# Eight of 32 shuffle blocks a channel copied by ScalarE instead of the DMA queue

## The edit

Of the 16 blocks in a group, the four with j = i keep their partitions. The queue no longer moves them; ScalarE copies them, group 1 of the channel before ahead of the second sigmoids, and group 0 of the present channel between `swap_high` and the source cast. A semaphore for each group (`kept_in`) tells TensorE and VectorE of the copies, and the queue's counts go from 256 to 192 a channel.

```diff
-    MOVES = 16
+    MOVED = 16 * 12
...
+        kept_in = [sem(f"kept_in{g}") for g in range(2)]
...
             def shuffle(n, g, groups):
                 for i in groups:
-                    for j in range(4):
+                    for j in (j for j in range(4) if j != i):
                         sp.dma_start(sigT[g][j * STACK:(j + 1) * STACK, i, :, :, :],
                                      turned[g][i * STACK:(i + 1) * STACK, j, :, :, :]).then_inc(shuffled[g], 16)
...
             def onto_sources(n, g, p):
 
-                pe.wait_ge(shuffled[g], 256 * n + 256)
+                pe.wait_ge(shuffled[g], MOVED * n + MOVED)
+                pe.wait_ge(kept_in[g], n + 1)
...
+            def keep_in(n, g):
+
+                act.wait_ge(turn_ready, 8 * n + 4 * (g + 1))
+                for i in range(4):
+                    rows = slice(i * STACK, (i + 1) * STACK)
+                    ins = act.copy(sigT[g][rows, i, :, :, :], turned[g][rows, i, :, :, :])
+                ins.then_inc(kept_in[g], 1)
...
                 sigmoids(n, 0)
                 if not first(n):
                     high_targets(n - 1)
+                    keep_in(n - 1, 1)
                     high_sources(n - 1, 0)
...
                 if not final(n):
                     swap_high(n + 1, 1 - p)
+                keep_in(n, 0)
                 if not first(n):
                     high_sources(n - 1, 1)
...
             channels(act, body)
+            keep_in(CHANNELS - 1, 1)
             high_targets(CHANNELS - 1)
...
                 if j % 2 == 0 and s == 0 and not first(n):
 
-                    dve.wait_ge(shuffled[g], 256 * n)
+                    dve.wait_ge(shuffled[g], MOVED * n)
+                    dve.wait_ge(kept_in[g], n)
```

## The program it belongs to

```python
qz_u = qz @ ternary_factor_u.T * SCALE      # (b, s, C * R), then to (b, C, s, R)
qz_v = qz @ ternary_factor_v.T * SCALE
message_F = jnp.einsum('bcsr,bctr->bcst', qz_u, qz_v)
qh = jax.nn.sigmoid(message_F / REG_H)
qh_v1 = jnp.einsum('bcst,bctr->bcsr', qh, qz_v)
qh_v2 = jnp.einsum('bcst,bcsr->bctr', qh, qz_u)
...
message_G = (qh_v1 @ ternary_factor_u + qh_v2 @ ternary_factor_v) * SCALE
```

## Baseline

| what | value |
|---|---|
| median of 3 runs | 2976.5 us (2971.67 to 2976.64) |
| the profiled execution's own time | 2979.55 us |
| its span | 2977.7 us |
| TensorE busy (share of the span) | 2705.4 us (91%) |
| VectorE busy | 1762.3 us (59%) |
| ScalarE busy | 1602.9 us (54%) |
| queue with the direct DMAs | 51.4% of 16 engines' span |
| waits of 1500 to 2400 us: TensorE's weight loads for shuffled blocks | 1.5 us, 2 times, longest 1.0 us |
| waits of 2620 to 2720 us: the same | 8.8 us, 2 times, longest 7.0 us |

### Its profile

The page is one execution under the profiler, slowest core; times in us unless marked ns, Lnnn a source line. Parts: engine busy times, 40 slices in busy tenths (PEclk is TensorE's granted clock), DMA queues, the critical chain, the costliest instruction groups (busy, mean ns, idle before and its releaser), DMA issues. The chain is left out here.

```text
span 2977.7 us, 53202 instructions
## 1 busy us (share of the span) xinstructions
PE 2705.4 (91%) x18770; PEld 1701.6 (57%) x18770; DVE 1762.3 (59%) x3418; ACT 1602.9 (54%) x2674; POOL 807.7 (27%) x1176
## 2 busy tenths in 40 slices
PE   5999999996379979999999999999999999974897
PEld 3555555664368845555555555555555555543786
DVE  7777677774357755555655555555555555544466
ACT  2666656656434455555555555565565555534343
POOL 4142423222355311111111111122121222213532
PEclk8999999998589989999999999999999999996998
DMA  5500000002224368888788787777777788864222
GB/s 104 79 15 15 15 15 8 15 15 72 64 91 129 98 146 189 189 189 188 194 188 188 185 189 184 184 185 177 182 187 172 183 194 191 192 164 163 56 76 86
DMA packets 196858, 383.94 MB, mean 129 GB/s; under 512 B 45377, under 2 KB 109002, under 8 KB 195242
## 3 DMA queue, kind: packets, MB, share of 16 engines
q1 hardware_dynamic: 188010, 363.33, 51.4%
q0 software_dynamic: 8640, 17.84, 1.8%
HBM read 38.10 MB, written 39.86 MB: 26 GB/s over the span
## 5 line engine op out<-in xcount | busy, mean ns | idle before, releaser
L2692 DVE STREAM_TRANSPOSE m_turned<-m_sig 128x1024 f32<-128x1024 f32 x512 | 613.8, 1228 | 483.9 <-ACT m_sig L2467 476.0
L2467 ACT ACTIVATE m_sig<-m_f_ps 128x1024 f32<-128x1024 f32 x512 | 496.6, 1022 | 285.6 <-PE m_f_ps L2314 285.4
L2327 PE MATMUL m_v_ps<-m_sig,m_tok 128*64 128x512 f32 x2048 | 498.1, 607 | 0.0
L2339 PE MATMUL m_v_ps<-m_sigT,m_tok 128*64 128x256 f32 x4096 | 466.4, 380 | 8.0 <-DMA m_sigT<-m_turned 7.9
L1025 DVE TENSOR_REDUCE a_maxima<-a_bank 128x1 f32<-128x512 f32 (+4 forms) x624 | 367.4, 643 | 124.7 <-PE a_bank L622 72.4
L786 ACT ACTIVATE a_prob<-a_bank 128x512 f32<-128x512 f32 (+1 forms) x608 | 321.5, 584 | 197.6 <-PE a_bank L634 194.1
L2314 PE MATMUL m_f_ps<-m_swap,m_own 64*128 64x512 f32 x1536 | 417.6, 404 | 8.0 <-DMA m_swap<-m_own 4.6
L2314 PE MATMUL m_f_ps<-m_own,m_swap 64*128 64x512 f32 x1536 | 417.9, 405 | 0.0
L2339 PEld LDWEIGHTS m_v_ps<-m_sigT,m_tok 128*64 128x64 f32 x4096 | 293.4, 137 | 206.9 <-issue 63.9
L2559 POOL TENSOR_TENSOR m_own<-m_uv,m_own 128x1024 fp32r<-128x1024 f32 x64 | 152.1, 2376 | 731.6 <-ACT m_own L2446 731.6
L2314 PEld LDWEIGHTS m_f_ps<-m_swap,m_own 64*128 64x128 f32 x1536 | 270.6, 186 | 102.7 <-issue 46.9
(11 more groups left out here) (462 smaller groups left out, 4290.2 us busy)
## 6 DMA issues: line engine op xcount, KB each, us to landing
m_sigT<-m_turned SPq DMA_DIRECT2D x2048, 128.0 KB
m_swap<-m_own SPq DMA_DIRECT2D x64, 256.0 KB, 3.2
f_t_rows<-f_sent_rows SPq DMA_DIRECT2D x142, 65.0 KB
f_sent_rows<-clear_rows SPq DMA_DIRECT2D x34, 260.0 KB, 9.6
k_apart<-a_kT SPq DMA_DIRECT2D x64, 128.0 KB, 2.4
m_swap<-m_own SPq DMA_DIRECT2D x64, 128.0 KB, 3.1
f_h<-back_rows SPq DMA_DIRECT2D x8, 512.0 KB, 6.2
rows<-back_rows SPq DMA_DIRECT2D x6, 512.0 KB, 4.3
```

The source lines that it names most:

```text
L2327: mm = pe.matmul(v2_ps[h * RANK:(h + 1) * RANK, :], tok[p][:, 0, j + s * SIDE, :], sig[j % 2][s][:, h * HALF:(h + 1) * HALF], start=(j == ...
L2339: mm = pe.matmul(v1_ps[h * RANK:(h + 1) * RANK, g * 2 * P:(g + 1) * 2 * P], tok[p][:, 1, jj, :], sigT[g][:, :, 2 * h:2 * h + 2, jj, :].rea ...
L2467: act.activation(sig[j % 2][s][:, :], f_ps[s][:, :], ACT.Sigmoid).then_inc(sig_ready, 1)
L2692: dve.transpose(turned[g][:, :, q, :, :], sig[j % 2][s][:, :].rearrange("p (t j a) -> p j t a", j=4, a=STACK)).then_inc(turn_ready, 1)
```

## A guess before measuring

The prediction took TensorE to set the pace in the message stage; about 0.5 us later in each of 64 channels, likeliest 30 us, less 3 at the end, gave about +27 us: 3003 us, range 2979 to 3028.

## Measured

The kernel now needs 2.0% more time.

| | before | after |
|---|---|---|
| median | 2975.68 us (8 runs, 2971.67 to 2977.21) | 3035.33 us (8 runs, 3029.35 to 3037.74) |
| span of the profiled execution | 2977.7 us | 3032.3 us |
| ScalarE busy | 1602.9 us (54%) | 2120.8 us (70%) |
| queue with the direct DMAs, share of 16 engines | 51.4% | 40.6% |

The ratio of after to before is 1.0201, 95% interval 1.019 to 1.0212: slower by about 60 us. The forecast was 3003 us, at most 3028.

A forecast was written before the change was run, and what follows sets the result against it.

The forecast's parts named there:

- That TensorE sets the pace and the queue's relief gives little: Message stage: TensorE busy 396.1 of 400 us, waiting only 1.5 us in 900 for shuffled blocks, so moving fewer gains little.
- The forecast's 3 us at the end: Last channels: TensorE's waits for shuffled blocks, 8.8 us in all, shrink by perhaps 3 us.
- That a copy of 32 partitions takes as long as one of 64: ScalarE copies: priced from a 64 by 1024 row of 1.04 us, so four take 3.9 to 4.2 us.
- The rival that narrow copies overlap or run shorter, all four within 3.7 us: ScalarE copies: kernel not slower, only the tail's saving left, 2974 us; within 0.2% had chance 0.17.
- That the first four copies, ahead of the second sigmoids, are hidden: ScalarE ahead of the second sigmoids: four copies nearly hidden in 4.1 us of idle time.
- That the other four make a plain channel about 0.5 us longer: ScalarE before the fourth sigmoids: four copies delay the next channel's first TensorE product about 0.5 us, 0.2 to 0.7.
- the forecast's upper bound of 0.7 us: Next channel's first product: 0.7 us late if a semaphore handover comes on top.
- "Times 64": Message stage: the delay per channel taken for all 64 channels, 13 to 45 us, likeliest 30.

## Review

### Why the forecast was wrong in size

The main cause of the measured 60 us is the place of four copies, 4.2 us of ScalarE's time, ahead of the source cast, the token copies and the fourth sigmoids. With only these four copies a channel the kernel took 1.0189 times the time before (with all eight 1.0201), with only the other four 1.0007. So ScalarE's added load as such cost next to nothing; what stood behind it in the order did. VectorE's transposes, which write the tiles that are copied, took 1228 ns before and after.

- **That TensorE sets the pace and the queue's relief gives little: right.** With 24 blocks moved and copies in the first channel alone, the time was 1.0012 times before, and TensorE's busy time in a 400 us stretch stayed at 398.1 us while the DMA share fell from 0.80 to 0.60. The forecast's 3 us at the end were about that: the waits for shuffled blocks there fell from 8.8 to 4.4 us, with the change as well.
- **That a copy of 32 partitions takes as long as one of 64: right.** Both took about 1044 ns, and four took 4.21 us, at the upper end of the forecast 3.9 to 4.2. The rival that narrow copies overlap or run shorter, all four within 3.7 us, fell with that. The Trainium skill, in "Perfetto Trace Analysis", section "Optimizing Scalar/DVE Operations", says that each ScalarE instruction has a data-access overhead and that larger operations can improve throughput if the engine is saturated; no run here measured that overhead by itself.
- **That the first four copies, ahead of the second sigmoids, are hidden: right but for two channels.** They filled the gap of 4.1 us that ScalarE had, and alone cost no time that can be measured. In two channels with routing work two table loads and a small activation stand in that place and the gap was 2.87 us; there the copies alone made the channel 1.3 us longer.
- **That the other four make a plain channel about 0.5 us longer: right.** It was 0.54 us, in 45 channels 24 us; the handover from the sigmoids to the product, which only the forecast's upper bound of 0.7 us counted, took 0.14 us. With one of these four copies put back on the queue, 1.05 us less, the plain channels were at their old length to 0.1 us in sum: the sigmoids then ended 0.78 us ahead of the product that needs them.
- **"Times 64": this is the step that failed.** The forecast read one plain channel and took its half microsecond for all 64. That is 9 us for the 18 channels that carry other work; they grew by 36.8 us. Eight of them, the first two and the six at the edges between batches, grew by 26 us. There other engines' work hangs on the late source cast and the late fourth sigmoids, and no slack was left: TensorE already waited for that work before the change. Three chains are in the traces. VectorE waited 4.77 us for the source cast, which stood behind the copies, and added the message to `x` late, so TensorE's wait for `x` grew from 1.10 to 3.66 us. Later fourth sigmoids made later transposes and a later sum of messages, so the turn of the input on TensorE waited 2.16 us instead of 0.78. In the first channels there is no work of an earlier channel on TensorE that could hide anything, and it waited 5.02 us for the sigmoids instead of 0.78. With the copies moved behind the fourth sigmoids in the first channel and seven others at the edges of batches, and nowhere else, 20 of the 60 us were gone.
- **The forecast had no term for the clock, which made the edges dearer.** Through the 3.66 us stall TensorE did nothing; in the 6 us behind it its granted clock was 0.51 (1.2 GHz) instead of 1.00 (2.4 GHz) before, and the same eight matmuls took 3.02 us instead of 1.94. That is 2.85 of the 5.4 us of that edge. The Trainium skill, in "TensorE: Matmul & The Clock Gate", section "What's actually happening", has it that "the default state is throttled, and activity releases the throttle"; the trace agrees, with 0.51 behind the stall, 0.93 in the next 6 us of work and 1.00 in the next channel. At the turn of the input the clock can be told from the wait. Behind the wait of 2.16 us it was 0.56 and the eight turns took 1.71 us; with only the copies ahead of the source cast, behind waits of 2.16 and 2.17 us, it stayed at 1.00 at two of the three edges, and they took 1.25 (a row of each kernel):

```profile
core 0: us, PE busy (x) PEld busy (x) DVE busy (x) ACT busy (x) POOL busy (x), PEclk, DMA share, GB/s
1434.70:1437.00 2.30, 2.30 (x12) 1.75 (x14) 1.19 (x2) 1.17 (x2) 0.00 (x0) 0.56 0.74 171
...
1842.00:1844.30 2.30, 2.30 (x18) 1.77 (x20) 1.53 (x3) 1.18 (x2) 0.02 (x1) 1.00 0.74 167
...
```

The first of these channels had grown by 2.84 us, the second by 1.46, so the lower clock cost 1.4 us there. Over the three edges with the turn of the input and two of the three with the turn of the message that makes about 10 of the 60 us (an estimate: three times 1.4 and twice 2.8).

The sum then closes: 34 us for 63 channels at 0.54 us, 22 more in the eight at the edges, 5 more in the ten with routing work, 61 in all, less 2 us in what the stage does after the last of them. Three things stay open. Six of the ten channels with routing work grew by 0.86 to 0.99 us, and did so too with only the four copies ahead of the source cast; ScalarE also copies turned rows ahead of the same place there, but that was not tried by itself. The three edges with the turn of the input were only moved, from 8.7 to 6.6 us: there the copies behind the sigmoids made TensorE wait 1.36 us for the copied blocks instead. And why the clock fell behind one wait of 2.16 us and not behind another of the same length is not shown.

### What to carry to other kernels

Work that is put on an engine with idle time is priced by the slack of the instructions behind it in its order, not by the engine's share of busy time: four such copies cost nothing in one gap and 55 us in another, and one of the eight less gave back 44 of 60 us. When the slack is a few tenths of a us, read it also in the channels that differ (the first, the last, the edges between batches), since a loop's plain body is the kindest place. A stall of TensorE can cost twice, once as a wait and once as a lower clock after it: 2.56 and 2.85 us at one edge here.

### What the runs showed of the hardware

Copies from SBUF to SBUF on ScalarE follow each other without overlap (four of 1044 ns in 4.21 us), while two sigmoids that read PSUM, of about 1.03 us each, take 1.94 us together. The memory alone does not decide it: three activations from SBUF to SBUF, 128 by 128 and of 484 ns each, took 1.26 us together. A copy over 32 partitions was no faster than one over 64 of the same 1024 elements (1044 and 1045 ns). Behind waits of 2.16 to 2.17 us TensorE's granted clock was 0.56 at one place and 1.00 at another.
